# Reordering the two attention channels of a transformer tower: output projection in pieces, FFN input products on GpSimd, V in ring banks

**Profile.** One profiled execution on the slowest core, in us unless ns is written; L12 is line 12 of the kernel. 1 busy time (PEld: TensorE's weight loads), 2 busy tenths in 40 slices (PEclk: granted clock), 3 DMA queues, 4 the chain that ended last, 5 costly groups with the idle time before them and its releaser, 6 DMA issues.

```text
span 260.4 us, 5096 instructions; the slowest of 8 cores (258.0 to 260.4 us)
## 1 busy us (share of the span) xinstructions
PE 181.7 (70%) x1972; PEld 96.3 (37%) x1972; DVE 200.7 (77%) x345; ACT 163.7 (63%) x245; POOL 154.6 (59%) x254
## 2 busy tenths in 40 slices
PE   0003037649785986999859999269599877979781
PEld 0001006527442454544425545135344433434340
DVE  3899997998664196476698865998786878898973
ACT  2895546955923059929578594276806799787630
POOL 2768986768438606724659874487730767763500
PEclk9999999797996896799999999957979999999997
DMA  4896993000049418000019966000000000010011
GB/s 110 263 350 215 302 324 110 5 3 5 3 52 313 147 20 302 0 3 0 1 24 276 243 153 196 0 1 0 3 0 0 3 0 1 0 41 2 0 71 49
DMA packets 7654, 23.38 MB, mean 90 GB/s; under 512 B 1600, under 2 KB 1728, under 8 KB 6464
## 3 DMA queue, kind: packets, MB, share of 16 engines
q1 hardware_dynamic: 7632, 23.08, 29.1%
HBM read 19.67 MB, written 1.05 MB: 80 GB/s over the span
## 4 chain that ended last, share of the span: by engine, by line
PE 35%; DVE 19%; POOL 16%; ACT 15%; issue 10%; DMA 2%; SPq 0%; POOLq 0%; DVEq 0%; ACTq 0%
PE ps L913 12%; PE ps L1759 3%; PE ps L983 3%; ACT w L147 3%; PE ps L1748 3%; PE ps L972 3%; PE ps L437 2%; DMA mats<-c_mats 2%; ACT w L454 2%; DVE w L686 1%; POOL f_u3b L1703 1%; PE ps L998 1%; DVE ps L683 1%; PE ps L232 1%; ACT QT L1132 1%
## 5 line engine op out<-in xcount | busy, mean ns | idle before, releaser
L913 PE MATMUL ps<-wi,xT 128*128 128x512 f32 x80 | 40.2, 654 | 3.2 <-DVE xT L1213 2.7
L169 ACT ACTIVATE slot<-slot,w_inv 128x2048 f32<-128x2048 f32 x12 | 23.6, 1998 | 13.6 <-DVE w_inv L165 13.5
L1759 PE MATMUL ps<-w,wi 128*128 128x512 f16 x128 | 29.0, 379 | 2.2 <-ACT f_gate L1797 1.3
L1703 POOL TENSOR_TENSOR f_u3b<-f_vb,wi 128x512 f32<-128x512 f32 x15 | 19.2, 1286 | 9.8 <-ACT f_q3b L1778 5.3
L913 PEld LDWEIGHTS ps<-wi,xT 128*128 128x128 f32 x80 | 16.2, 212 | 22.2 <-issue 18.2
L1258 DVE TENSOR_REDUCE mneg<-ps 128x4 f16<-128x1024 f32 x16 | 18.9, 1214 | 2.3 <-PE ps L998 2.3
L1154 ACT ACTIVATE PT<-ps 128x1024 f32<-128x1024 f32 x16 | 15.4, 1023 | 6.6 <-PE ps L1065 6.6
L1759 PEld LDWEIGHTS ps<-w,wi 128*128 128x128 f16 x128 | 12.2, 98 | 17.6 <-ACT f_gate L1797 1.8
L437 PE MATMUL ps<-w 128*32 128x32 f32 x512 | 12.0, 215 | 9.5 <-POOL first_of_third L581 4.6
L408 PE MATMUL ps<-va,mats 128*128 128x256 f32 x16 | 6.9, 535 | 16.6 <-DVE va L654 16.6
L437 PEld LDWEIGHTS ps<-w 128*32 128x32 f32 x512 | 11.0, 126 | 14.1 <-issue 13.0
(11 more groups left out here) (259 smaller groups left out, 554.0 us busy)
## 6 DMA issues: line engine op xcount, KB each, us to landing
slot<-L_ffn_w SPq DMA_DIRECT2D x12, 1024.0 KB, 8.7
wi<-L_attn_W_in SPq DMA_DIRECT2D x4, 768.0 KB, 9.2
f_re<-w SPq DMA_DIRECT2D x4, 288.0 KB, 2.9
f_im<-w SPq DMA_DIRECT2D x4, 288.0 KB, 3.3
wo<-L_attn_W_out SPq DMA_DIRECT2D x1, 1024.0 KB, 8.1
wi<-L_ffn_g SPq DMA_DIRECT2D x1, 1024.0 KB, 9.0
out<-X SPq DMA_DIRECT2D x4, 256.0 KB, 2.0
small<-s4d_c SPq DMA_DIRECT2D x1, 512.0 KB, 5.1
```

The lines of the kernel that those rows point to most:

```text
L169: act.activation(self.piece(i), self.piece(i), ACT.Tanh, scale=self.inv[:, w:w + 1]).then_inc(self.squashed, 1)
L913: ins = pe.matmul(ps[:, bank, :], xT[:, k, tok], wi[:, k, cols], start=(k == 0), stop=(k == KD - 1))
L1703: pool.tensor_tensor(u3[:, cols], v[:, cols], g3[:, cols], ALU.mult).then_inc(K["f_u3"], 1)
L1759: ins = pe.matmul(ps[:, 2 * i + j % 2, :], qT[:, t, i, k, :], wT[:, k, 512 * j:512 * j + 512], start=(k == 0), stop=(k == KD - 1))
```

**Timings so far.**

| what | before |
|---|---|
| median of 3 runs | 262.66 us (262.57 to 264.65) |
| profiled execution, its time | 262.23 us |
| its span, slowest core (core 5) | 260.4 us |
| busy PE, DVE | 181.7 (70%), 200.7 (77%) |
| busy ACT, POOL | 163.7 (63%), 154.6 (59%) |
| chain that ended last: PE, DVE, POOL, ACT, issue | 35%, 19%, 16%, 15%, 10% |

**Reference program.**

```python
h = ssm_kernel(x, ...)                                   # (16, 256, 512): two batches a core, called channels
Xn = (X - mu) * rsqrt(var + 1e-5) * ln_w + ln_b          # attention block, 16 heads of 32
Q, K, V = split(Xn @ W_in)
Q, K = rope(Q), rope(K)
probs = softmax(Q @ K.T / sqrt(32))
h = layernorm(h + (probs @ V) @ W_out + X)
# FFN, per token row; act_quant rounds to 8 bits by the row's largest value, weights are ternary
linear_bit(x, w, g) = act_quant(rmsnorm(x) * g) @ ternary(w)   # ternary: round(tanh(w/s)) * arctanh(s), s = mean|w|
h = layernorm(h + linear_bit(silu(linear_bit(h, w1, g1)) * linear_bit(h, w2, g2), w3, g3))
```

**Change tried.** Semaphores are counted anew for the new order. What moves:

- Channel 0: half of the last Q/K projection, and then the V projection of channel 1 in pieces of two k-steps, go between the score groups, into the ring banks (V was made in bank 2, after context(3) and between the stacks). The stacks all use banks 0 to 3, and DVE copies stacks 3 and 7, ACT the other six. V leaves the ring banks after the last context. low_parts of the second tile goes from POOL to DVE.
- Channel 1: output(t, k) is one k-step after each row-maximum group (was all four k-steps after groups 1 and 3). The second residual and the norm's statistics come after the row maxima.
- The four products with g1 and g2 (first_gains) go from DVE to POOL, ahead of the arctanh work. largest, scales and factor go later: scales and factor are after context_out(1), not before it. last_outputs(0) comes ahead of context(3).
- ACT: high(c, 1), the copies of the weights' squash and the stack copies are placed anew.

```diff
         RING0, CTX0 = 4, 6
-        STACK_BANK = {2: 0, 3: 1, 4: 3, 5: 0, 6: 1, 7: 3}
-        V_BANK = 2
+        STACKS, STACKS_OF_DVE = 8, (3, 7)
+        STACKS_OF_ACT = tuple(i for i in range(STACKS) if i not in STACKS_OF_DVE)
         a_const = sem("a_const")
...
         RING_USES = [(-2, "X", 1)]
-        RING_USES += [(-1, *use) for use in (("E", 2), ("E", 3), ("T", 0), ("T", 1), ("X", 0), ("X", 1))]
-        RING_USES += [(0, *use) for use in (("E", 0), ("E", 1), ("E", 2), ("E", 3), ("T", 0), ("T", 1))]
+        RING_USES += [(-1, *use) for use in (("E", 2), ("E", 3), ("X", 0), ("X", 1))]
+        RING_USES += [(0, *use) for use in (("E", 0), ("E", 1), ("E", 2), ("E", 3), ("V", 0), ("V", 1))]
         RING_USES += [(c, "O", t) for c in range(1, B + 1) for t in range(TT)]
...
+        def stack_out_done(eng, c, i):
+            if i in STACKS_OF_DVE:
+                eng.wait_ge(a_tout7, 2 * (c + 1) + STACKS_OF_DVE.index(i) + 1)
+            else:
+                eng.wait_ge(a_tout, 6 * (c + 1) + STACKS_OF_ACT.index(i) + 1)
+        def values_in_sbuf(eng, c):
+            if c == 0:
+                eng.wait_ge(a_vout, TT)
+            else:
+                for t in range(TT):
+                    _, s, m = Ring(c - 1).of("V", t)
+                    eng.wait_ge(ring_free[s], m + 1)
         def rotate(eng, r, t, step, n):
...
         def gpsimd(pool):
@@ -876,6 +892,9 @@
                 if prev:
                     norm.inverse_deviation(pool, c - 1)
                 if c == 1:
+                    for t in range(TT):
+                        front.first_gains(pool, t, t)
+                if c == 1:
                     front.arctanh.series(pool, second)
                     front.arctanh.start(pool, third)
                     for _ in range(Arctanh.HALVINGS - 1):
@@ -885,8 +904,6 @@
                 if not direct(c):
                     for g in range(4):
                         sum_keys(g)
-                if nxt:
-                    low_parts(pool, c, 1)
                 if c == 1:
...
-                for k in range(KD):
+                for k in ks:
                     ins = pe.matmul(ps[:, bank, :], xT[:, k, tok], wi[:, k, cols], start=(k == 0), stop=(k == KD - 1))
...
+            def project_to_ring(r, use, t, n, ks=range(KD)):
+                bank, s, m = r.of(*use)
+                if m and ks[0] == 0:
                     pe.wait_ge(ring_free[s], m)
-                project(bank, j // 2, j % 2).then_inc(ring_full[s], 1)
-            def stacks(r, c, i):
+                ins = project(bank, t, n, ks)
+                if ks[-1] == KD - 1:
+                    ins.then_inc(ring_full[s], 1)
+            def project_qk(r, j, ks=range(KD)):
+                project_to_ring(r, ("E", j), j // 2, j % 2, ks)
...
-                if i < 2:
-                    bank, s, m = r.of("T", i)
-                    pe.wait_ge(ring_free[s], m)
-                    full = ring_full[s]
-                else:
-                    bank, full = STACK_BANK[i], a_t
-                    if i >= 5:
-                        pe.wait_ge(a_tout, 5 * (c + 1) + i - 4)
+                bank = i % 4
+                if i >= 4:
+                    stack_out_done(pe, c, i - 4)
+                elif c >= 0:
...
+                def output(t, k):
+                    bank, s, m = r.of("O", t)
+                    if k == 0:
+                        pe.wait_ge(ring_free[s], m)
+                    if t == 0 and k == 0:
                         pe.wait_ge(attn.out_loaded, 16)
                         pe.wait_ge(a_ctx, 4 * c)
-                    bank, s, m = r.of("O", t)
-                    pe.wait_ge(ring_free[s], m)
-                    for k in range(KD):
-                        ins = pe.matmul(ps[:, bank, :], CT[:, k, t * P:(t + 1) * P], wo[:, k, :], start=(k == 0), stop=(k == KD - 1))
-                    ins.then_inc(ring_full[s], 1)
+                    ins = pe.matmul(ps[:, bank, :], CT[:, k, t * P:(t + 1) * P], wo[:, k, :], start=(k == 0), stop=(k == KD - 1))
+                    if k == KD - 1:
+                        ins.then_inc(ring_full[s], 1)
...
+                    if prev:
+                        output(*divmod(j, KD))
                     if nxt and j in (3, 5, 7):
                         project_qk(r, j // 2 - 1)
...
                 if nxt:
-                    project_qk(r, 3)
+                    project_qk(r, 3, (0, 1))
...
-                        pe.wait_ge(a_vout, 2 * (c + 1))
+                        values_in_sbuf(pe, c)
...
                 scores(0)
                 scores(1)
+                if nxt:
+                    project_qk(r, 3, (2, 3))
                 for g in range(3):
                     scores(2 * g + 2)
                     scores(2 * g + 3)
+                    if nxt:
+                        t, ks = ((0, (0, 1)), (0, (2, 3)), (1, (0, 1)))[g]
+                        project_to_ring(r, ("V", t), t, 2, ks)
                     context(g)
                 if nxt:
-                    stacks(r, c, 0)
-                    stacks(r, c, 1)
-                    pe.wait_ge(a_exp, 8 * c + 8)
-                    stacks(r, c, 2)
-                    stacks(r, c, 3)
+                    project_to_ring(r, ("V", 1), 1, 2, (2, 3))
+                    for i in range(4):
+                        stacks(c, i)
+                if c == B - 1:
+                    last_outputs(c, (0,))
                 context(3)
                 if c == B - 1:
-                    last_outputs(c, (0, 1, 2))
+                    last_outputs(c, (1, 2))
                     front.inputs(pe, 0, 3)
                 if nxt:
-                    values(V_BANK, 0)
-                    for i in range(4, 7):
-                        stacks(r, c, i)
-                    pe.wait_ge(a_vout, 2 * (c + 1) + 1)
-                    values(V_BANK, 1)
-                    stacks(r, c, 7)
+                    for i in range(4, STACKS):
+                        stacks(c, i)
                 else:
                     last_outputs(c, (3,))
...
+            def stack_out(c, i):
+                act.wait_ge(a_t, STACKS * (c + 1) + i + 1)
                 t, half = i // 4, 8 * (i % 2)
                 dst = QT if i % 4 < 2 else KT
                 act.copy(dst[0:KM, half:half + 8, t * P:(t + 1) * P],
-                         bank16(bank)[0:KM, :].rearrange("p (h q) -> p h q", h=8)).then_inc(free, 1)
+                         bank16(i % 4)[0:KM, :].rearrange("p (h q) -> p h q", h=8)).then_inc(a_tout, 1)
...
-                    weights.squash(act, 2, 1)
                 if nxt:
                     high(c, 0)
                 exps(0)
+                if c == 1:
+                    weights.squash(act, 2, 0)
                 if nxt:
                     high_again(0)
+                exps(1)
+                if nxt:
                     high(c, 1)
-                exps(1)
                 if c == 1:
                     for t in range(TT):
                         act.wait_ge(norm.out, t + 1)
                         front.sum_squares(act, 0, t, t)
                 exps(2)
+                if c == 1:
+                    weights.squash(act, 2, 1)
                 if nxt:
                     high_again(1)
                 exps(3)
                 if c == 1:
                     weights.squash(act, 2, 2)
                 if nxt:
-                    for i in range(4):
-                        stack_out(r, c, i)
+                    for i in STACKS_OF_ACT:
+                        stack_out(c, i)
                 if c == 1:
                     front.quantise(act, 0)
-                if nxt:
-                    stack_out(r, c, 4)
-                    stack_out(r, c, 5)
-                if c == 1:
                     front.inputs_out(act, 0, 0, 3)
                     front.quantise(act, 1, (0,))
-                if nxt:
-                    stack_out(r, c, 6)
                 if c == 0:
...
+            def values_from_ring(r, c, t):
+                dve.wait_ge(a_pv, 4 * (c + 1))
+                bank, s, m = r.of("V", t)
+                dve.wait_ge(ring_full[s], m + 1)
+                dve.tensor_copy(V[:, t, :], ps[:, bank, :]).then_inc(ring_free[s], 1)
+            def stack_out(c, i):
+                dve.wait_ge(a_t, STACKS * (c + 1) + i + 1)
+                t, half = i // 4, 8 * (i % 2)
+                dve.tensor_copy(KT[0:KM, half:half + 8, t * P:(t + 1) * P],
+                                bank16(i % 4)[0:KM, :].rearrange("p (h q) -> p h q", h=8)).then_inc(a_tout7, 1)
             def opening():
...
+                def residual(t):
+                    bank, s, m = r.of("O", t)
+                    norm.residual(dve, c - 1, t, bank, ring_full[s], ring_free[s], m + 1)
                 for j in range(8):
                     row_max(j)
-                    if c == 1 and j == 5:
+                    if c == 1 and j == 6:
                         weights.invert(dve, 2)
-                    if prev and j in (1, 4):
```

(133 more changed lines are left out.)

10 lines of the change are left out of this document (removed).

**Effect.** New time over old: 1.0125, so slower.

The changed kernel is slower: 267.59 us median (5 runs, 265.52 to 275.46) against 264.65 us for the kernel before (5 runs, 262.57 to 279.99), and the ratio is 1.0125 with a 95% interval of 1.0071 to 1.0179.

What follows compares the result with a forecast made beforehand. TensorE was taken to bound channel 0's end, GpSimd channel 1. Gains of 3 and 3 us, later statistics, added products and shorter work behind the scales gave a 2.3 us gain: 260.3 us, range 257.8 to 263.2.

Steps and rivals of the forecast that it cites:

- GpSimd's list from the statistics to f_rms: Channel 1: GpSimd works 17 us in order from the norm's statistics (165.9 us) to f_rms (182.85 us), bounding the later work.
- f_rms comes at 187 to 189 us: Channel 1, GpSimd: f_rms predicted at 187 to 189 us, against 182.85 us before the change.
- 5.6 predicted: Channel 1, GpSimd: four added gain products ahead of arctanh, 1.4 us each, about 5.6 us together.
- some 3 us less predicted: Channel 1, GpSimd: arctanh perhaps 3 us shorter, as VectorE, freed of 2.6 us, may hinder it less.
- The statistics begin some 3 us later: Channel 1: GpSimd can begin the norm's work near 169 us, some 3 us after the 165.9 us of before.
- two gains of 3 us: 3 us from V projections filling TensorE's gaps in channel 0, 3 us from output k-steps overlapping TensorE and VectorE.
- 9 us of a later place: Channel 1: statistics behind all maxima and the second residual, an estimated 9 us further down VectorE's list.
- The FFN starts at 195.5 to 198 us: End of channel 1: FFN predicted to start at 195.5 to 198 us instead of 198.78, a gain near 2.3 us.
- one context_out less: Channel 1, behind the scales: only context_out(2) and (3) remain, one fewer than before, 2.2 us.
- The strongest way to the other side: TensorE waits for GpSimd, starts FFN at low clock; f_rms 5.6 us late; about 264 us. Slower by over 1%: chance 0.12.
- The FFN keeps its length: From the FFN's start to the end: its 61.6 us stay as they are.

**Why the prediction was wrong.**

The prediction was 260.3 us, a gain near 2.3 us, with a range of 257.8 to 263.2; the kernel took 267.59 us, and the ratio to the kernel before was 1.0125 (1.0071 to 1.0179). The direction was wrong.

**The main cause of the measured outcome.** The change puts the four products with the FFN's gains on GpSimd, ahead of arctanh work that needs neither them nor the norm, and the products cannot start before VectorE has written the norm. VectorE writes it no later than before (170.95 us, not 171.64 us, in core 3), but the arctanh steps, which used to start 5.2 us ahead of it, now stand behind it and behind 5.21 us of products: they begin at 176.79 us instead of 166.43 us. GpSimd stands idle for 11.96 us ahead of the norm's inverse deviation (5.73 us in the same core before), then works 19.0 us to f_rms, and VectorE, TensorE and ScalarE wait 7 to 8 us each for it. Three runs show it. That piece alone, put into the kernel before, made it 1.0386 of its time (1.0296 to 1.0475). With the products put back on VectorE in the kernel after, its span fell by 3.95 us, more than the 3.15 us lost. And with the products left on GpSimd but the arctanh work ahead of the norm, in the idle time, the span fell from 262.05 to 256.05 us. The Trainium skill, "Perfetto Trace Analysis", Optimization Strategy, advises to find the gaps of the engine that limits and make what it waits for start sooner. The trace agrees: TensorE's gap of 7.51 us waited in the end for f_rms, and with f_rms 7.40 us earlier the span was 6.0 us shorter.

Point by point, what the prediction said and what came:

- *GpSimd's list from the statistics to f_rms sets the FFN's start.* Right. Shortened by putting one arctanh behind f_rms, it let the FFN begin 9.55 us earlier. But in the kernel after it is no longer the statistics that start this stretch, it is the moment at which VectorE writes the norm. With the output projection whole again the statistics came 5.48 us earlier, the products 0.34 us earlier, and the span did not change (262.10 against 262.05 us).
- *f_rms comes at 187 to 189 us.* The median core has 189.19 us, just past the edge. Its terms held, but for the start: the products took 5.21 us (5.6 predicted), the arctanh work 12.38 us instead of 16.25 us (some 3 us less predicted), so that rs to f_rms grew by 2.05 us only.
- *The statistics begin some 3 us later, near 169 us, since two gains of 3 us go against 9 us of a later place.* They began 4.41 us later, at 170.19 us. The place cost 8.00 us (rs came 4.66 us ahead of the mask before and 3.34 us behind it after). The gains were overrated: channel 1's maxima began 1.61 us earlier, not 3, and the mask was ready 3.59 us earlier, not 6. V's projections did fill TensorE's gaps, but VectorE's list was full by then: V's two copies (1.27 us) stand behind the last context_out, TensorE waited 2.31 us for the first of them, and the first pieces of the output ran at low clock, 2.08 us instead of 1.02 us.
- *The FFN starts at 195.5 to 198 us, instead of 198.78: a gain near 2.3 us.* This is the step that failed; the FFN started at 199.98 us against 196.96 us before, on median cores. The term of the sum that was mis-sized is the way from f_rms to the FFN. I took it as some 9 us where 15.9 us were before, a saving of near 7 us. It measured 10.79 us against 14.23 us, a saving of 3.44 us. Nearly half of the error lies in the row read: 198.78 us is of the slowest core, whose stretch had 1.65 us more than the 14.12 us of five of the eight cores; its granted clock was 0.81 from 188 to 197 us, where core 3 had 1.00. The other part is mostly the low clock after the long wait, which the sum left out: four output products took 3.78 us instead of 1.98 us. The reason given for the saving was wrong too, one context_out less (2.2 us): in either kernel one context_out stands between the scales and TensorE's next product. What left the way instead are the last context products (1.9 us) and eight of the twelve output products that ran in one piece before (5.42 us for the twelve), since the change puts them ahead of the wait.
- *The strongest way to the other side: TensorE runs dry, starts again at the low clock, near 264 us.* The mechanism was there and I gave it too little weight: TensorE waited 7.51 us and lost 1.80 us in its next four products, though by the FFN's first products the clock was high again (16 of them took 3.62 us in both kernels). Its 264 us were 1.3 us over the 262.66 us that I started from; 1.0125 of the same start is 265.9 us, so even this rival was too mild.
- *The FFN keeps its length.* Right: 62 us on both sides.

The page "TensorE: Matmul & The Clock Gate" of the Trainium skill, What's actually happening, says that the array's idle state is 1.2 GHz and that activity raises it to 2.4 GHz. The trace agrees: the granted clock was 0.72 of full speed from 186 to 198 us, a stretch with the wait in it, and products of the same shape took 1.98 us ahead of the wait and 3.78 us behind it.

Was the channel 0 half a loss? By itself, with channel 1 left as before, the median core ended at 258.95 us against 258.90 us. It brought the statistics 1.67 us forward and had lost that at the FFN's start: the way to f_rms grew by 1.02 us and the way on to the FFN by 0.84 us. The second part is a matter of which cores are counted: the way was 14.12 us in one of its four cores and 15.6 to 15.8 us in three, and the kernel before has the same two lengths, in five cores and in three. Why the way to f_rms grew, by 0.2 us in two cores and by 1.0 us in the other two, stays open.

**What to carry to other kernels.**

On an engine that runs its list in order, an operation that waits for another engine holds back all that stands behind it; so price a move by what it will wait for and what stands behind it, not by its own duration (products that took 6.16 us on GpSimd cost 9.75 us in the kernel before). Put work that needs nothing into the wait that the list already has: the same work in another order took 6 us off the span. And follow the list past the first goal: putting 9 us of it off until after f_rms started the FFN 9.55 us earlier, and 8 us of that were lost again at the next norm.

**What the runs showed of the hardware.**

The long wait cost TensorE twice, the 7.51 us and the low clock behind it: 1.8 us more for four products of 512 columns (3.78 against 1.98 us).

GpSimd was held up beside VectorE. In core 3 before, one arctanh step on a single column took 1.71 us at 170.51 us, while VectorE copied the mask (170.38 to 171.60 us), and the same step 0.56 us at 178.87 us:

```profile
170.51 1.71 POOL L1604 TENSOR_TENSOR arctanh<-arctanh 128x1 f32<-128x1 f32 x1
...
178.87 0.56 POOL L1604 TENSOR_TENSOR arctanh<-arctanh 128x1 f32<-128x1 f32 x1
```

The Trainium skill, "SBUF — State Buffer", Who interferes with whom, says that the two share a pair of ports, and that when VectorE runs in a mode that takes both ports, which a copy can enter, the one that issues later is blocked until the other's instruction is done. The trace agrees: the step ended at 172.22 us, 0.62 us after the mask copy, which is about its own length. VectorE was slowed as well in the kernel after, where low_parts was moved to it: its second subtraction took 1.75 us against 0.81 us for the first. Both ran beside GpSimd's sums of keys, one of which took 1.73 us where the one ahead of it took 1.27 us; which engine held the other at which moment the rows do not show.
